# Attention in a six-stage kernel: another order of the work within a step

**Trace summary.** One profiled execution on the slowest core, in us unless ns is written; L12 is line 12 of the kernel. 1 busy time (PEld: TensorE's weight loads), 2 busy tenths in 40 slices (PEclk: granted clock), 3 DMA queues, 4 the chain that ended last, 5 costly groups with the idle time before them and its releaser, 6 DMA issues. The chain is left out here.

```text
span 3685.7 us, 56367 instructions
## 1 busy us (share of the span) xinstructions
PE 2416.8 (66%) x14050; PEld 1563.3 (42%) x14053; DVE 2075.3 (56%) x5883; ACT 1141.6 (31%) x2153; POOL 1410.0 (38%) x1537
## 2 busy tenths in 40 slices
PE   3483888888888883655079979208885507997920
PEld 1361434443433431544058868203332406886810
DVE  7755666666666647648313345438896822334643
ACT  2122544444444443112034434101110203443410
POOL 0011010010100000001477777756663057777775
PEclk9695666666676666885589989658997558998965
DMA  3601222222222210010145555210001014554522
GB/s 104 226 0 38 53 47 45 48 52 52 52 48 43 51 32 10 0 66 6 33 129 166 162 141 164 79 42 0 0 0 71 1 37 138 162 167 137 168 68 80
DMA packets 335829, 268.93 MB, mean 73 GB/s; under 512 B 42188, under 2 KB 309394, under 8 KB 335250
## 3 DMA queue, kind: packets, MB, share of 16 engines
q1 hardware_dynamic: 201618, 150.67, 15.4%
q0 software_dynamic: 32768, 67.17, 5.8%
q10 hardware_dynamic: 101376, 50.34, 5.6%
HBM read 141.22 MB, written 125.83 MB: 72 GB/s over the span
## 5 line engine op out<-in xcount | busy, mean ns | idle before, releaser
L1119 DVE TENSOR_REDUCE att_maxima<-all_psum 128x2 f32<-128x512 f32 x512 | 340.4, 684 | 172.8 <-PE all_psum L784 170.1
L911 ACT ACTIVATE att_exps<-all_psum 128x512 f32<-128x512 f32 x512 | 297.5, 591 | 217.6 <-PE all_psum L772 216.1
L736 POOL TENSOR_TENSOR att_by_cos<-att_projected,att_cos 128x512 f32<-128x512 f32 x32 | 38.0, 1186 | 708.7 <-ACT att_projected L917 708.7
L772 PE MATMUL all_psum<-att_q_stack,att_k_stack 75*128 75x256 bf16 x1024 | 270.2, 364 | 30.3 <-DMA att_q_stack<-att_maxima_parts 26.2
L784 PE MATMUL all_psum<-att_k_stack,att_q_stack 72*128 72x256 bf16 x1024 | 258.9, 347 | 46.6 <-DVE att_maxima L1119 32.1
L1566 POOL DMA_INDIRECT moe_a_gathered<-slots_y,moe_a_gather_slots x256 | 246.5, 963 | 79.1 <-issue 76.5
L1566 POOL DMA_INDIRECT moe_b_gathered<-slots_y,moe_b_gather_slots x256 | 246.0, 961 | 79.1 <-issue 76.6
L1725 DVE TENSOR_SCALAR moe_a_lin<-all_psum 128x512 f32<-128x512 f32 x96 | 66.4, 692 | 329.4 <-ACT moe_a_act_glu L1678 329.1
L1725 DVE TENSOR_SCALAR moe_b_lin<-all_psum 128x512 f32<-128x512 f32 x96 | 66.4, 692 | 328.7 <-ACT moe_b_act_glu L1678 328.3
L796 PE MATMUL all_psum<-att_exps,att_v_and_one 128*32 128x256 f32 x2048 | 223.0, 518 | 34.9 <-ACT att_attended_T L922 34.7
L1536 POOL DMA_INDIRECT slots_x<-moe_b_x_to_scatter,moe_b_scatter_slots x192 | 192.0, 1000 | 58.9 <-issue 58.2
(11 more groups left out here) (512 smaller groups left out, 5571.9 us busy)
## 6 DMA issues: line engine op xcount, KB each, us to landing
slots_x<-zeros SPq DMA_DIRECT2D x48, 512.0 KB, 7.0
moe_a_slot_x<-slots_x SPq DMA_DIRECT2D x96, 256.0 KB
slots_y<-moe_a_slot_y ACTq DMA_DIRECT2D x96, 256.0 KB
moe_b_slot_x<-slots_x SPq DMA_DIRECT2D x96, 256.0 KB
slots_y<-moe_b_slot_y ACTq DMA_DIRECT2D x96, 256.0 KB
att_k_stack<-att_parts SPq DMA_DIRECT2D x192, 96.0 KB
att_parts<-att_qk_parts SPq DMA_DIRECT2D x64, 192.0 KB
att_q_stack<-att_parts SPq DMA_DIRECT2D x128, 64.0 KB
```

The source lines that it names most:

```text
L772: last = pe.matmul(bank[B_ATT[c % 2]][:, n * SEQ:(n + 1) * SEQ], stack_k[u][:, h * SEQ + kt * P:h * SEQ + (kt + 1) * P], stack_q[u][:, h * ...
L911: act.activation(probs[:, c % RING, :], bank[B_ATT[c % 2]], ACT.Exp, scale=float(1.0 / np.sqrt(DH))).then_inc(exp_ready, 1)
L1119: dve.tensor_reduce(maxima[:, qt, CH * pair:CH * (pair + 1)], bank[B_MAX[c % 2]].rearrange("p (h k) -> p h k", h=CH), AXX, ALU.max).then_i ...
```

**Old kernel.**

| what | value |
| --- | --- |
| median of three runs | 3695.68 us |
| profiled execution | 3687.51 us, span 3685.7 us |
| PE (matmul) busy | 2416.8 us, 66% |
| DVE (VectorE) busy | 2075.3 us, 56% |
| ACT (ScalarE) busy | 1141.6 us, 31% |
| POOL (GpSimd) busy | 1410.0 us, 38% |
| mean granted TensorE clock | 0.753 |

**Reference program.**

```python
b, c, dims = x.shape                                   # 32, 256, 128
kv = _ln(x, kvn_w, kvn_b) @ kv_w + kv_b
kv = kv.reshape(b, c, 2, HEAD, HD).transpose(2, 0, 3, 1, 4)
k, v = (kv[0], kv[1])
q = (_ln(x, qn_w, qn_b) @ q_w + q_b).reshape(b, c, HEAD, HD).transpose(0, 2, 1, 3)
q = _rotary(q, x, rh_w, rh_b)
k = _rotary(k, x, rh_w, rh_b)
qn = _ln(q, ln_w, ln_b)
kn = _ln(k, ln_w, ln_b)
scores = jnp.einsum('bhqd,bhkd->bhqk', qn, kn) / np.sqrt(HD).astype(np.float32)
attn = jax.nn.softmax(scores, axis=-1)
a = jnp.einsum('bhqk,bhkd->bhqd', attn, v)
a = a.transpose(0, 2, 1, 3).reshape(b, c, dims)
return a @ out_w + out_b
```

**Modification.** The maxima chunks follow the attention chunks by one instead of three. The late half of the maxima is transposed after chunk 1 of the next step and not ahead of it. On every engine the small operations move to other chunk numbers: rotation and centring of a sequence start one step earlier, division goes from ahead of the chunks to chunks 6 and 8, the output to chunks 12 to 15. In SyncE's list the early half of the stacks is queued ahead of the early rows of maxima. The waits that guard shared banks are altered to fit. The operations themselves are the same.

```diff
--- before.py
+++ after.py
@@ -555,7 +555,7 @@
     CH = 2
     NC = H * BT // CH
     RING = 8
-    LAG = 3
+    LAG = 1
     QUAD = 4
     VC = 32
     QKR = 2 * D + 1
@@ -642,15 +642,15 @@
         def run(engine, step):
 
 
-            first, last = 3, 29
-            assert (last - first) % 2 == 0 and last + 2 < NB
+            first, last = 3, 27
+            assert (last - first) % 2 == 0 and last + 4 < NB
             for i in range(-3, first):
-                step(i, i % 2, i >= 0, i >= 1, i >= -1, i >= -2, True)
+                step(i, i % 2, i >= 0, i >= 1, i >= -1, i >= -2, True, True)
             with engine.Fori(0, (last - first) // 2) as j:
                 for v in range(2):
-                    step(2 * j + first + v, (first + v) % 2, True, True, True, True, True)
+                    step(2 * j + first + v, (first + v) % 2, True, True, True, True, True, True)
             for i in range(last, NB + 1):
-                step(i, i % 2, i < NB, True, i + 1 < NB, i + 2 < NB, i + 3 < NB)
+                step(i, i % 2, i < NB, True, i + 1 < NB, i + 2 < NB, i + 3 < NB, i + 4 < NB)
 
         @block.sync
         def _(sp):
@@ -672,18 +672,18 @@
                 sp.dma_start(bias[part:part + 1, :], bpart[:, part, :]).then_inc(bias_moved, 16)
             sp.wait_ge(set_up, 1)
 
-            def maxima_rows(b, v, half, attended_chunks):
+            def maxima_rows(b, v, half):
                 wait(sp, mpart3_ready, 2 * b + half + 1)
                 for part in range(PARTS):
-                    if part == 1 and attended_chunks is not None:
-                        wait(sp, att_psum, attended_chunks)
                     sp.dma_start(stack_q[v][NINE * DH + part:NINE * DH + part + 1,
                                             half * HH * SEQ:(half + 1) * HH * SEQ], mpart[:, half, part, :]
                                  ).then_inc(max_moved[v][half], 16)
 
-            def store_parts(b, v):
+            def store_parts(b, v, attended_chunks):
                 wait(sp, part3_ready, b + 1)
                 for side in range(2):
+                    if side == 1:
+                        wait(sp, att_psum, attended_chunks)
                     sp.dma_start(parts_dram[v, side].rearrange("(a p) t -> p a t", a=PARTS), zpart[:, side, :, :]
                                  ).then_inc(parts_stored[v], 16)
 
@@ -701,19 +701,18 @@
                         sp.dma_start(stack_q[v][at + (PARTS - r) * DH:at + PARTS * DH, cols], some(0, 0, r)
                                      ).then_inc(stacked[v][half], 16)
 
-            def step(i, u, attend, finish, maxima_, prepare, project_):
+            def step(i, u, attend, finish, maxima_, prepare, project_, scale_):
                 if maxima_:
                     wait(sp, att_psum, NC * i)
                     load_stacks(1 - u, 1)
                 if attend:
-                    maxima_rows(i, u, 1, None)
+                    maxima_rows(i, u, 1)
                 if prepare:
-                    store_parts(i + 2, u)
-                if maxima_:
-                    maxima_rows(i + 1, 1 - u, 0, NC * i + NC // 2 if prepare and attend else None)
-                if prepare:
+                    store_parts(i + 2, u, NC * i + NC // 2)
                     wait(sp, parts_stored[u], of_parity(i + 2, u, 2))
                     load_stacks(u, 0)
+                if maxima_:
+                    maxima_rows(i + 1, 1 - u, 0)
 
             run(sp, step)
             for u in range(2):
@@ -727,28 +726,28 @@
             pool.memset(pool_fence[:, :], 0.0).then_inc(fence_ready, 1)
             pool.wait_ge(fence_ready, 1)
 
-            def step(i, u, attend, finish, maxima_, prepare, project_):
-                if prepare:
-                    b = i + 2
+            def step(i, u, attend, finish, maxima_, prepare, project_, scale_):
+                if maxima_:
+                    wait(pool, pv_done, NC // CH * i)
+                    wait(pool, proj_ready, BT * (i + 2))
+
+                    pool.tensor_tensor(pool_fence[:, u:u + 1], pool_fence[:, 2:3], pool_fence[:, 2:3], ALU.add)
+                    for t in range(BT):
+                        last = pool.tensor_copy(v1[:, 1 - u, t, :, 0:DH],
+                                                proj[:, 1 - u, t, QKR:].rearrange("p (h d) -> p h d", d=DH))
+                    last.then_inc(v_ready, 1)
+                if project_:
+                    b = i + 3
                     heads = lambda a: a.rearrange("p t (h d) -> p t h d", d=DH)
                     wait(pool, proj_ready, BT * (b + 1))
                     wait(pool, spread_ready, b)
-                    pool.tensor_tensor(heads(by_cos[:, :, :]), heads(proj[:, u, :, 0:2 * D]),
+                    pool.tensor_tensor(heads(by_cos[:, :, :]), heads(proj[:, 1 - u, :, 0:2 * D]),
                                        cos[:, :, :].unsqueeze(2).broadcast_to([P, BT, 2 * H, DH]), ALU.mult
                                        ).then_inc(cos_done, 1)
                     wait(pool, cos_done, b + 1)
                     wait(pool, centred_ready, b)
                     wait(pool, sin_ready, b + 1)
                     pool.tensor_tensor(y[:, :, :], by_cos[:, :, :], by_sin[:, :, :], ALU.add).then_inc(rope_ready, 1)
-                if maxima_:
-                    wait(pool, pv_done, NC // CH * i)
-                    wait(pool, proj_ready, BT * (i + 2))
-
-                    pool.tensor_tensor(pool_fence[:, u:u + 1], pool_fence[:, 2:3], pool_fence[:, 2:3], ALU.add)
-                    for t in range(BT):
-                        last = pool.tensor_copy(v1[:, 1 - u, t, :, 0:DH],
-                                                proj[:, 1 - u, t, QKR:].rearrange("p (h d) -> p h d", d=DH))
-                    last.then_inc(v_ready, 1)
 
             run(pool, step)
 
@@ -801,7 +800,7 @@
 
             def x_to_T(b):
                 wait(pe, xn_ready, b + 1)
-                wait(pe, attT_ready, b - 3)
+                wait(pe, mrest_ready, min(2 * (b - 3) + 2, 2 * NB) if isinstance(b, int) else 2 * (b - 3) + 2)
                 for t in range(BT):
                     last = pe.transpose(bank[B_X][:, t * P:(t + 1) * P], xn[:, t, :], core.ident[:, :])
                 last.then_inc(xT_psum, 1)
@@ -809,7 +808,7 @@
             def project(b, t):
                 wait(pe, xT_ready, b + 1)
                 if t == 0:
-                    wait(pe, x_ready, b - 3)
+                    wait(pe, x_ready, b - 4)
                 else:
                     wait(pe, proj_ready, BT * b + t)
                 pe.matmul(bank[B_PROJ][:, 0:QKR + D], xT[:, t * P:(t + 1) * P], w[:, :], start=True, stop=False)
@@ -818,7 +817,7 @@
 
             def z_to_T(b):
                 wait(pe, z_ready, b + 1)
-                wait(pe, att_ready, BT * (b - 2))
+                wait(pe, att_ready, BT * (b - 3))
                 for side in range(2):
                     for t in range(BT):
                         last = pe.transpose(bank[B_Z][:, side * SEQ + t * P:side * SEQ + (t + 1) * P],
@@ -828,7 +827,7 @@
             def o_to_tokens(b, t):
                 wait(pe, oT_ready, 2 * b + 2)
                 if t == 0:
-                    wait(pe, zT_ready, min(b + 3, NB) if isinstance(b, int) else b + 3)
+                    wait(pe, zT_ready, min(b + 4, NB) if isinstance(b, int) else b + 4)
                 else:
                     wait(pe, att_ready, BT * b + t)
                 for quad in range(QUAD):
@@ -838,7 +837,7 @@
 
             def attended_to_T(b):
                 wait(pe, att_ready, BT * (b + 1))
-                wait(pe, mrest_ready, min(2 * b + 4, 2 * NB) if isinstance(b, int) else 2 * b + 4)
+                wait(pe, mrest_ready, min(2 * b + 5, 2 * NB) if isinstance(b, int) else 2 * b + 5)
                 for t in range(BT):
                     last = pe.transpose(bank[B_X][:, t * P:(t + 1) * P], att[:, t, :], core.ident[:, :])
                 last.then_inc(attT_psum, 1)
@@ -856,43 +855,46 @@
 
                 wait(pe, max_ready, NC * b + NC // 2 * (half + 1))
                 if half == 0:
+                    wait(pe, mrest_ready, 2 * b)
                     wait(pe, xT_ready, min(b + 3, NB) if isinstance(b, int) else b + 3)
                 else:
-                    wait(pe, mrest_ready, 2 * b + 1)
+                    wait(pe, xT_ready, min(b + 3, NB) if isinstance(b, int) else b + 3)
+                    wait(pe, attT_ready, b - 1)
                 for t in range(BT):
                     last = pe.transpose(bank[B_X][0:HH, t * P:(t + 1) * P], maxima[:, t, half * HH:(half + 1) * HH],
                                         core.ident[:, :])
                 last.then_inc(max_psum, 1)
 
-            def step(i, u, attend, finish, maxima_, prepare, project_):
-                if attend:
-                    maxima_to_T(i, 1)
-                    wait(pe, v_ready, i + 1)
-                for c in range(NC + LAG):
```

(169 more changed lines are left out.)

**Predicted.** The step's start sets the step; VectorE's 21.2 us bounds the gain at 10.5 us. About 2.5 plus 1.5 to 2 less 0.3 us leaves 3.7 us a step, times 32 = 118 us, so 3578 us, range 3480 to 3680.

**Effect.** Change in run time: +0.92%.

The kernel after takes 3724.97 us (median of 4 runs, 3721.93 to 3733.72), the kernel before 3694.93 us (median of 4, 3689.5 to 3698.03): a ratio of 1.0092, 95% interval 1.0072 to 1.0113. The change makes the kernel slower by about 30 us, where 117 us less were forecast.

The account below looks back on a forecast made before the run.

Parts of the forecast that it names:

- The thin start costs, about 2.5 us of it come back: Step's start, 8 us with 5.06 us of PE work: maxima chunks beside attention chunks return about 2.5 us.
- The new waits cost 0.3 us a step: Token transpose at chunk 2 waits for late maxima's chain, stack halves needed one chunk in: 0.3 us a step off.
- The other wait that it named, for the stack halves: Both stack halves are needed one chunk into a step: a new wait, counted within the 0.3 us a step.
- 1.5 to 2 us more as the stretch at half clock shortens: Stretch at clock 0.50, 1009 to 1021 us, behind the step's start: its shortening returns 1.5 to 2 us more.
- A thin place is paid for twice, by the clock: Thin step start loses PE time, then the clock stands at 0.50: a matmul pair takes 0.61 instead of 0.38 us.
- The strongest way to slower is a bubble that keeps the clock down: A bubble in each step keeps clock 0.50 throughout: 35 us a step, about 110 us more, 3805 us; slower 0.17.

**Why the prediction was wrong.**

**The outcome.** The kernel became 0.9% slower, about 30 us, because of one part of the new order: the late maxima are transposed behind chunk 1 of the next step instead of ahead of its chunk 0. Their transpose shares a PSUM bank with the token transpose of chunk 2, and VectorE frees that bank only behind a normalisation of 1.8 us and a reduction. PE pauses there for 2.8 us on average in each of the attention's 32 steps, 3.00 us in the step looked at, and the clock stands at 0.50 before, in and behind the pause. With that one part put back and all else of the new order kept, the kernel took 3574.48 us, 3.1% less than the kernel before and about 4% less than the kernel after.

**"The thin start costs, about 2.5 us of it come back": held.** The three waits of PE at the old step's start (for the late maxima, for their rows, for the attended tiles) came to 3.4 us a step before and 1.0 us after, so 2.4 us came back. The reading of the clock beside it was off: the forecast let the thin start come first and the half clock follow from 1009 us, but in the trace of before the clock is at 0.50 from 1002.3 us on, ahead of two of the three waits.

```profile
1002.30:1022.20 19.90, 17.14 (x88) 9.12 (x89) 14.22 (x42) 7.86 (x17) 1.90 (x4) 0.50 0.31 60
```

**"The new waits cost 0.3 us a step": the step that failed.** The forecast named the right wait, the token transpose behind the late maxima's chain, and priced it by judgement. The trace shows 2.8 us a step for it, more than nine times the 0.3 us. All waits outside the old start together grew by 3.1 us a step (2.1 to 5.2 us), and so PE's idle time rose from 5.6 to 6.2 us a step. The other wait that it named, for the stack halves, did not appear in these steps. The 0.3 us could have been checked from the diff and the trace of before: on VectorE the new order puts the normalisation at chunk 0 (it runs from 1018.59 to 1020.38 us in the trace of before, 1.8 us) ahead of the operation that frees the bank, and PE's list has the transpose that needs the bank one chunk later. With the normalisation moved behind that operation the pause was 1.10 us and the kernel took 3684.69 us, about 35 us less than the kernel after.

**A second pause was not foreseen.** The rotation and its radius operations, which used to stand at the step's start where VectorE had no maxima to reduce, now stand at chunk 7 ahead of one. PE waits 1.91 us for it. With the five radius operations moved on by two chunks the runs lay between 3652 and 3716 us, median 3697 us, against about 3720 us for the kernel after: a gain, of uncertain size. Together with the later normalisation they gave 3656.1 us, 0.9% under the kernel before.

**"1.5 to 2 us more as the stretch at half clock shortens": this failed too in the kernel after.** The stretch at 0.50 did not shorten: it lasts about 24 of the 34.1 us of a step, where before it was about 20 of 32.4 us. The same matmuls take 27.9 us of busy PE a step instead of 26.8 us, 1.1 us more. With 0.6 us more of idle time that is the 1.7 us by which a step grew. With the late maxima back in their old place the clock term came as forecast: 24.4 us busy, 2.4 us less than before, and a step of 28.2 us.

**"A thin place is paid for twice, by the clock": right in some of the kernels, wrong in others.** The clock can be worth more than the waits. With three added matmuls put into each of the two pauses, so that PE does 4.2 us more work a step, it is 0.98 and the kernel takes 3539.51 us. The same matmuls at chunks 13 and 15, with a pause left at chunk 2, took 3827.0 us at a clock of 0.72. But less idle time did not always bring clock back. PE's idle time was nearly the same, 3.6 to 3.9 us a step, in four kernels: with the normalisation moved the clock was 0.62, with both moves 0.65, with the late maxima put back 0.77, with the pauses filled 0.98. The Trainium skill, "TensorE: Matmul & The Clock Gate", section "A second HAM failure mode: psum-queue depth-cycling", tells of a kernel in which short, frequent idle times between groups of matmuls made the clock alternate between its two levels and cost throughput; this case's trace agrees, with pauses of 1.9 and 3.0 us in a step and a clock that alternates between 1.00 and 0.50 in each.

**"The strongest way to slower is a bubble that keeps the clock down": that is near to what happened, with a smaller size.** The forecast took the clock to be 0.50 throughout and came to 3805 us. In fact the clock is at 0.50 for about 24 of the 34 us of a step, and the end of the stage runs at 1.00 (before at 0.59) and takes 31.8 instead of 47.1 us. Whether the bubble is what keeps it down is not shown: the clock falls eleven us ahead of that pause. The chance given to it, 0.17, was too low for a wait that was already in view and not priced.

**What stays open.** Maxima one chunk behind attention instead of three, and the new order of the DMA queue, were not tried alone; they are within the part that gains as a whole. What sets the clock is not settled: neither the sum of idle time nor the pause behind the rotation alone does, as that pause was gone in the kernel with both moves (0.4 us in 20 steps) and the clock was still 0.65. Nor is it settled why the clock came back 9 us behind a pause in one kernel and not within 23 us in another. Of the 6.0 us a step between the two places of the late maxima, 2.5 us are idle time and 3.5 us busy time at a lower clock; this is read from one profile of each, not from a separate run.

**What to carry to other kernels.**

When small operations are spread over a pipeline, list for each moved one the operation that frees its buffer, and what stands ahead of that operation on its own engine; price this sum before anything else. An engine list in order makes a buffer that is shared between two chains a wait for everything queued ahead of its release. And where the granted clock alternates within a step, read PE's idle time and its busy time for the same matmuls apart. Here putting the late maxima back in their old place took 2.5 us of idle time and 3.5 us of busy time out of a step, while two other edits took out as much idle time and got no clock for it; so the clock's share is a thing to measure and not to count on.

**What the hardware showed that was not expected.**

Six more matmuls of 128x385 float32 a step, put where PE waited anyway, made the whole kernel 5% faster (3539.51 us against about 3720 us), with the granted clock at 0.98 instead of 0.65. Three other kernels with as little idle time of PE a step (3.6 to 3.8 us) stood at 0.62, 0.65 and 0.77. And the low level can outlast the pause for long: with the radius operations moved, PE was busy for 22.36 of 23 us at 0.50 and the clock had still not risen.
